# Moving a feed-forward quarter from in front of the shifted scores to between the weighing bursts, second layer

## What was changed

In the layer-1 passes the quarter `mlp_down(j - 2, 3)` no longer stands in front of the first shifted burst. Its first half (6 products, the first 128 of the 256 hidden columns) goes between weighings 1 and 2 of the first batch, its second half behind weighing 5, in front of the second batch's first shifted burst. Only the second half signals. The products, their order among themselves and the other engines' instructions are the same.

```diff
             def attend_two_sources(j):
 
 
-                mlp_down(j - 2, 3)
                 shifted(j, 0, 0, 4)
                 turn_max(j, 1)
                 shifted(j, 0, 4, 6)
-                weigh(j, 0, 0, 4)
+                weigh(j, 0, 0, 2)
+                mlp_down(j - 2, 3, (0,))
+                weigh(j, 0, 2, 4)
                 shifted(j, 0, 6, 8)
                 weigh(j, 0, 4, 6)
+                mlp_down(j - 2, 3, (1,))
                 shifted(j, 1, 0, 2)
                 weigh(j, 0, 6, 8)
                 shifted(j, 1, 2, 6)
@@
-            def mlp_down(j, i):
+            def mlp_down(j, i, halves=(0, 1)):
                 pe.wait_ge(hid_split, SLICES * j + i + 1)
...
-                for k in range(2):
+                for k in halves:
                     for t in range(2):
                         a = (hid_hi[:, i % 2, k, t * P:t * P + P], hid_lo[:, i % 2, k, t * P:t * P + P])
 
                         mm = product(mlp_bank[:, t * D:t * D + D], *a, *weight(W_PROJ + i, k, slice(0, D)),
                                      i == 0 and k == 0 and t == 0, i == SLICES - 1 and k == 1, shared=True)
-                mm.then_inc(mlp_full if i == SLICES - 1 else hid_used, 1)
+                if 1 in halves:
+                    mm.then_inc(mlp_full if i == SLICES - 1 else hid_used, 1)
```

## What the kernel has to compute

```python
x = _L0_xattn_ref(x, ctx_2048, ...)              # layer 0: one source
x = _L1_xattn_ref(ctx_2048, x, mask, ...)        # layer 1: two sources

# layer 1
h = jnp.concatenate([x, latents], axis=1)
q = (latents @ q_w + q_b).reshape(b, k_len, NH, DH)
kv = (h @ kv_w + kv_b).reshape(b, p + k_len, NH, DH, 2)
attn = jnp.einsum('bkhd,bnhd->bhkn', q, kmat) / DH
attn = jnp.where(full_mask[:, None, None, :], attn, -jnp.inf)
attn = jax.nn.softmax(attn.astype(jnp.float32), axis=-1)
attn_out = jnp.einsum('bhkn,bnhd->bkhd', attn, v).reshape(b, k_len, H)
attn_out = attn_out @ out_w + out_b + residual
out = rmsnorm(attn_out, postnorm_w)
out = jax.nn.gelu(out @ mlp_w1 + mlp_b1) @ mlp_w2 + mlp_b2
return out + residual
```

## The kernel as it stood

| what | value |
|---|---|
| time, median of 3 runs (lowest to highest) | 306.29 us (304.02 to 306.61) |
| the profiled execution: its own time / its span | 306.74 us / 304.9 us |
| TensorE matmul (PE) busy | 281.8 us, 92% |
| TensorE weight load (PEld) busy | 258.2 us, 85% |
| VectorE (DVE) busy | 213.6 us, 70% |
| ScalarE (ACT) busy | 185.1 us, 61% |
| GpSimd (POOL) busy | 113.3 us, 37% |
| mean granted TensorE clock | 0.983 |

### Profiler output for the unedited kernel

How to read it: one execution, slowest core, us unless ns; L and a number is a source line. 1 busy time by engine, 2 the same in 40 slices (tenths; PEclk the granted TensorE clock), 3 DMA queues, 4 the chain that set the end, 5 groups by cost and what they waited for, 6 DMA issues and landing times.

```text
span 304.9 us, 7275 instructions
## 1 busy us (share of the span) xinstructions
PE 281.8 (92%) x2745; PEld 258.2 (85%) x2745; DVE 213.6 (70%) x424; ACT 185.1 (61%) x360; POOL 113.3 (37%) x147
## 2 busy tenths in 40 slices
PE   4899799879998999999999999999898999989896
PEld 3898598569977998999979998789896899867896
DVE  7888767885687668559864598996885259742653
ACT  4668525862979196728497297964846634675341
POOL 8024455500575154504425134974342502220400
PEclk9999689999999999999999999999998899999999
DMA  6931384239513782582136611367013381010011
GB/s 190 300 134 37 86 224 145 52 77 207 155 46 81 174 260 46 140 209 56 31 83 159 154 37 36 73 186 187 11 37 74 86 217 45 1 38 2 0 37 35
DMA packets 18162, 31.62 MB, mean 104 GB/s; under 512 B 4802, under 2 KB 7498, under 8 KB 18122
## 3 DMA queue, kind: packets, MB, share of 16 engines
q1 hardware_dynamic: 15936, 27.80, 34.5%
q0 software_dynamic: 2016, 3.33, 4.1%
q10 hardware_dynamic: 176, 0.03, 0.1%
HBM read 10.19 MB, written 1.05 MB: 37 GB/s over the span
## 4 chain that ended last, share of the span: by engine, by line
PE 55%; issue 13%; DVE 11%; POOL 7%; ACT 6%; DMA 5%; ACTq 0%; POOLq 0%; DVEq 0%
PE bank L399 24%; PE mlp_bank L399 9%; PE o_bank L533 5%; PE bank L517 5%; DMA q_stack<-neg_maxT 4%; DVE neg_max L1162 4%; PE bank L498 3%; PE bank L436 3%; DVE k_lo L1146 2%; ACT probs L896 2%; PE bank L576 2%; POOL x_sb L1398 1%; POOL q_stack L1423 1%; POOL y_lo L1367 1%; DVE w_lo L1058 1%
## 5 line engine op out<-in xcount | busy, mean ns | idle before, releaser
L1162 DVE TENSOR_REDUCE neg_max<-bank 128x2 f32<-128x512 f32 (+1 forms) x96 | 59.9, 683 | 8.7 <-PE bank L498 8.1
L916 ACT ACTIVATE gelu_raw<-bank,vec 128x256 f32<-128x256 f32 x64 | 26.9, 471 | 50.6 <-PE bank L399 50.1
L896 ACT ACTIVATE probs<-bank 128x512 f32<-128x512 f32 x64 | 33.6, 604 | 10.0 <-PE bank L517 8.2
L517 PE MATMUL bank<-q_stack,k_stack 98*128 98x256 f32 x192 | 32.9, 306 | 6.3 <-DMA q_stack<-neg_maxT 4.4
L399 PE MATMUL bank<-y_hi,w_hi 128*128 128x256 f32 x128 | 37.5, 293 | 0.0
L517 PEld LDWEIGHTS bank<-q_stack,k_stack 98*128 98x128 f32 x192 | 26.5, 199 | 11.9 <-DMA q_stack<-neg_maxT 5.9
L498 PE MATMUL bank<-k_stack,q_stack 97*128 97x128 f32 (+1 forms) x256 | 35.5, 282 | 0.9 <-ACT turned L833 0.4
L399 PE MATMUL bank<-y_lo,w_hi 128*128 128x256 f32 x128 | 36.2, 283 | 0.0
L399 PE MATMUL bank<-y_hi,w_lo 128*128 128x256 f32 x128 | 36.2, 282 | 0.0
L399 PE MATMUL mlp_bank<-w_hi,hid_hi 128*128 128x256 f32 x120 | 34.9, 291 | 1.2 <-DVE hid_lo L1234 1.2
L533 PE MATMUL o_bank<-probs,v_ones 128*32 128x128 f32 x768 | 32.6, 291 | 1.7 <-ACT probs L896 1.2
(11 more groups left out here) (148 smaller groups left out, 741.6 us busy)
## 6 DMA issues: line engine op xcount, KB each, us to landing
w_raw<-weights SPq DMA_DIRECT2D x24, 256.0 KB, 4.8
q_stack<-q_hi SPq DMA_DIRECT2D x48, 128.0 KB, 2.7
k_stack<-k_hi SPq DMA_DIRECT2D x72, 64.0 KB, 2.0
q_stack<-q_lo SPq DMA_DIRECT2D x28, 128.0 KB, 3.1
ctx_raw<-ctxT SPq DMA_DIRECT2D x8, 256.0 KB, 2.7
k_stack<-k_lo SPq DMA_DIRECT2D x28, 64.0 KB
x_sb<-x SPq DMA_DIRECT2D x4, 256.0 KB, 6.4
q_stack<-q_hi POOLq DMA_DIRECT2D x8, 128.0 KB, 3.3
```

Source lines behind the costliest of these rows:

```text
L517: mm = pe.matmul(bank[:, k * T:k * T + T], k_stack[0:MAX_ROW + 1, 0 if s else ctx_slot(j), p, quad // 2, cols], q_stack[0:MAX_ROW + 1, p, ...
L896: nc.scalar.activation(probs[:, m % PT_RING, :], bank[:], ACT.Exp, scale=scale).then_inc(drained("ST", j, b, i), 1)
L916: nc.scalar.activation(gelu_raw[:, i % 2, f, :], bank[:, f * T:f * T + T], ACT.Gelu_apprx_tanh, bias=col(layer(j), V_FCB, 2 * i + f)).then ...
L1162: nc.vector.tensor_reduce(neg_max[:, b, first:first + 2 * heads - 1:2], bank[:].rearrange("p (h n) -> p h n", h=heads), AX.X, ALU.max, neg ...
```

## Timing with the edit

Change in run time: +3.0%.

The changed kernel takes 314.01 us (median of 4 runs, 313.36 to 315.94) against 306.45 us before (4 runs): ratio 1.0298, 95% interval 1.0251 to 1.0346. It is slower by 3.0%, more than the 0.9% forecast and above the top of the range, 310.3 us. The profiled execution took 313.54 us, its span is 311.7 us (304.9 before), its mean granted clock 0.973 (0.983 before).

A forecast was written before the change was run, and what follows sets the result against it. VectorE's reductions and low keys bound the head of each pass; behind it TensorE and ScalarE are nearly full. 2.8 + 0.2 = 3.0 us, less 0.3 for gaps: 306.3 + 2.7 = 309.0 us, range 306.5 to 310.3.

The forecast's parts named there:

- Taking the quarter from in front gains nothing: Head of layer-1 passes: the fifth shifted burst still waits for low keys, the row transfer starts no earlier; no gain.
- The quarter costs 1.4 us a pass behind it: First two layer-1 passes: the quarter pushes everything behind it, 1.4 us a pass, 2.8 us together.
- small gaps between weighing and shifted bursts: Between weighing and shifted bursts: gaps the halves may cover, 0.3 us taken off the sum.
- In the last two passes the quarter only fills waits, 0.2 us: Last two layer-1 passes: the quarter fills TensorE's 1.39 and 1.26 us row waits, costing 0.05 and 0.18 us.
- the first two passes carry nearly all of the loss: Layer-1 attention: 2.8 us of the 3.0 us sum falls in the first two passes, 0.2 in the last two.
- the delay kept in full: From the end of attention on: TensorE leads, so the delay is kept.

## Looking back

### Why the prediction was wrong

The forecast was 309.0 us, between 306.5 and 310.3; the time is 314.0 us. The direction was right, the size was not. The main causes of the measured outcome are two. First, at its new place the quarter costs 1.76 us in each of the four layer-1 passes, 7.0 us together. Second, without the quarter in front TensorE's granted clock falls from 2.4 to 1.2 GHz in three of the four passes, which costs another 5.7 us; with two unread products put in front the kernel took 308.8 us, and its trace has the clock at full in all four passes. Against this stand 4.2 us of waits and half clock in the last two passes of the kernel before, 1.0 us given back between two passes, and 0.7 us by which layer 0 happened to end earlier: 7.0 + 5.7 - 4.2 - 1.0 - 0.7 = 6.8 us, the difference of the two spans (311.7 and 304.9).

**Taking the quarter from in front gains nothing: right.** From the turn of a pass's first maxima to the fifth shifted burst it took 7.74, 8.30, 8.09 and 5.51 us before and 7.73, 8.30, 8.10 and 5.51 us after. VectorE's reductions and low keys set that stretch; the 1.44 us of products in front had filled TensorE's wait for them. The second batch's row transfer did not start earlier either: in pass 4 it is issued 7.28 us behind the first batch's before and 7.27 us after.

**The quarter costs 1.4 us a pass behind it: too small, 1.76 us measured.** The prediction took the 1.44 us of twelve products in a row. Cut in halves between weighings it is longer. From the chain of waits of pass 5, before:

```profile
190.97 1.01 PE o_bank L533 x32
191.99 0.67 PE bank L517 x4
192.66 0.57 PE o_bank L533 x16
193.23 0.67 PE bank L517 x4
```

and after, at full clock:

```profile
193.54 0.57 PE o_bank L533 x16
194.11 0.91 PE mlp_bank L399 x6
195.02 0.57 PE o_bank L533 x16
195.60 0.67 PE bank L517 x4
196.26 0.57 PE o_bank L533 x16
196.84 0.91 PE mlp_bank L399 x6
197.74 0.47 PE bank L517 x4
```

Each half takes 0.91 us instead of 0.72, and splitting the weighing costs 0.13 us more (0.57 + 0.57 against 1.01); the next burst gives 0.20 us back (0.47 against 0.67): 1.82 + 0.13 - 0.20 = 1.75 us. The prediction took off 0.3 us in all for small gaps between weighing and shifted bursts. The next burst does give 0.20 us back in each pass, but the splitting takes 0.13 us of it away again, and the longer halves outweigh it.

**In the last two passes the quarter only fills waits, 0.2 us: wrong.** The prediction read the waits of 1.39 and 1.26 us for the row of maxima as belonging to those passes. They belong to that execution. Before, the transfers of that row needed, from issue to landing (the view of the tile's instructions):

```profile
DMA to landing us min/median/max: 1.7/1.9/3.9
```

The second batch's row, the one that the waits were for, took 2.2, 2.0, 3.9 and 3.3 us in passes 4 to 7. The late two stand in the chain of waits before:

```profile
228.83 3.92 DMA q_stack<-neg_maxT
...
267.31 3.33 DMA q_stack<-neg_maxT
```

In the changed kernel it took 2.2, 2.0, 2.0 and 1.7 us. In the seven traces of this case 5 of its 28 transfers in layer 1 took more than 3 us. With the change in the last two passes alone it took 2.3, 2.0, 2.0 and 1.7 us, so there was no late row to be covered, yet that kernel took 310.3 us against 304.8 us. So the 1.76 us fall due in all four passes. The same run disproves that the first two passes carry nearly all of the loss. That the step is not the largest error between the two profiled executions is luck: at full clock the last two passes would take 20.4 us where the kernel before took 21.1 us, since two late rows and a stretch at half clock happened to fall into its execution.

That a quarter inside does cover a late row, when there is one, can be seen in two kernels. With twelve unread products in front and the quarter inside the row took 3.3 and 3.2 us in passes 5 and 6, and those passes still took 10.21 us like the others. With two unread products in front it took 3.9 us in pass 6, as late as the one that cost 1.39 us before, and the pass took 10.21 us too:

```profile
230.83:241.04 10.21, 10.15 (x164) 7.57 (x164) 4.35 (x6) 6.76 (x13) 2.02 (x3) 1.00 0.25 60
```

So the idea behind such a place works. It insures against a wait (1.4 us at most in the trace before) that comes now and then, for 1.76 us each time.

**The clock was left out of the sum: 5.7 us, the largest error.** With the quarter gone, TensorE works in small pieces from the first shifted burst to the fifth, as these lines of the changed kernel's timeline show (weight loads, pass 4):

```profile
150.21 0.30 PEld L517 LDWEIGHTS bank<-q_stack,k_stack 98*128 98x128 f32 x2 [0.30 <-DVE neg_max L1165]
...
150.81 0.30 PEld L517 LDWEIGHTS bank<-q_stack,k_stack 98*128 98x128 f32 x2 [0.30 <-DVE neg_max L1165]
...
151.47 0.09 PEld L505 LDWEIGHTS bank<-ident_sb,neg_max 128*16 128x16 f32 x1 [0.36 <-DVE neg_max L1165]
```

A pair of loads, then as long idle, again and again. Before, the eight loads of that stretch were one piece:

```profile
151.36 1.03 PEld L517 LDWEIGHTS bank<-q_stack,k_stack 98*128 98x128 f32 x8
```

In the changed kernel the clock then stood at half for 3.4 us in pass 4, 3.4 us in pass 6 and 6.8 us in pass 7. In pass 5, with the same pieces of loads, it stayed up, and the pass took 10.21 us; the others took 11.70, 11.67 and 12.92 us. The differences are 1.49, 1.46 and 2.71 us, 5.66 us together. That these are the price of the clock, and that the bare front is part of its cause, is shown by putting products nobody reads in front of the changed kernel: with twelve the clock was 1.00 in all four passes, every pass took 10.21 us, and the kernel 308.5 us; with only two (0.24 us) the clock was 1.00 in all four too, the passes took 10.20 to 10.21 us, and the kernel 308.8 us. The mean clocks of four executions of the changed kernel were 0.957 to 0.973; with two products in front they were 0.978 to 0.989.

The Trainium skill, page "TensorE: Matmul & The Clock Gate", section "A second HAM failure mode: psum-queue depth-cycling", tells of a kernel whose TensorE idles briefly and often between groups of products while it cycles through PSUM banks, until its clock swings between the two levels. The trace agrees in the picture (pieces of 0.30 us with 0.30 us of idle, each waiting for a bank that VectorE frees). By that rule the bare front by itself could bring the clock down. One fall agrees: with the change in the last two passes alone, the clock was at half in pass 6 from 228.90 us on, 2.2 us ahead of the quarter's first product inside (231.06 us) and before any product of a quarter had run inside in that kernel. In the changed kernel the clock fell at 232.1 us in pass 6 and at 269.6 us in pass 7, 1.5 and 2.6 us ahead of the quarter's first product in these passes; only in pass 4 (153.6 us) had that product just begun (153.43 us).

But a bare front does not bring it down each time. The clock stayed up in pass 5 of the changed kernel; and with the front quite bare and only two products inside, it was 1.00 in all four passes of the trace and 0.986 in the mean of ten executions, close to the 0.988 of the kernel before beside it. What makes the fall frequent with the quarter inside, although it mostly comes ahead of the quarter in its pass, stays open. The quarter also delays all that follows, so its products and the shift in time are both possible, and no run here separates them.

**Given back.** From pass 5's output to pass 6's first maxima the way is 20.61 us after and 21.62 us before: 1.0 us of pass 5's delay is taken up there. That was not in the forecast, which had the delay kept in full. The way is 20.61 or 20.62 us in all three traces with the quarter inside in pass 5, and 21.26 to 21.62 us in the four without the whole quarter there. In the trace before, TensorE waits on this way 0.37 us for a transfer of high keys and 0.42 us for VectorE's maxima, and in the trace after for neither. Whether these two waits are all of it was not tried.

**Not settled.** At full clock the quarter's place should cost 7.0 - 1.0 = 6.0 us, but with twelve unread products in front the kernel was only 3.7 us slower than the one before, and with two 3.6 us. The missing 2.3 us or so fit the waits for late rows and the half clock that the kernel before pays in some of its executions (4.2 us in the profiled one) and the others do not. This is an inference from one trace of each, not a measurement.

### What to carry to other kernels

Work that stands in front of a wait for another engine can be free, as the quarter was here; moved to a stretch in which TensorE has hardly any idle time it cost its full length, and more because it was cut between products of another shape (0.91 us a half against 0.72). Before filling a wait for a DMA, ask whether the wait comes in every pass and in every execution: here a wait of more than 1 us for the row came in two of four layer-1 passes of the trace before and in none of the trace after. When filler is taken away from TensorE, look at the granted clock of the stretches behind it and not only at the waits, since two unread products in front were enough to keep the clock here.

### What the runs showed of the hardware

A small row transfer (8 KB, issued by GpSimd) landed in 1.7 to 1.9 us in the median of each trace, and in layer 1 now and then in 3.2 to 3.9 us. Before, this happened beside other traffic (pass 6: 79 GB/s while it was under way) and nearly without (pass 7: 7 GB/s). In the passes with a late row before, the clock fell to half in one (pass 6, 3.4 us at half) and not in the other.

Adding 0.24 us of unread products in front of each of four passes made the changed kernel's mean granted clock go from 0.957-0.973 to 0.978-0.989 and its time from 1.0298 to 1.0148 of the time before. Taking as much away from the front of a kernel with little inside (two products moved from the front to behind the sixth weighing) left the clock at 0.986 in the mean against 0.988. So how much filler the clock needs could not be read off one kernel for the other.
